# A macaron block: the weights' low halves reloaded behind attention, and the tile table split from the segment ends

## What was changed

Six edits. The low halves of two pieces of expert weights are made on VectorE instead of GpSimd. `slots` is split: `ends` writes the segment ends from the counts, and `slots`, which makes the table of expert tiles, has a place of its own in VectorE's order. In attention's order the places of the last group, then `ends`, then the table come in that sequence; it was table first, places last. The reload of the lows starts behind the last output projection instead of under attention, in four pieces of the gate-up part and four of the down part, each held by a step of the last group's routing. Group 6 of the second FFN has a row buffer of its own (slot 2), and the second round of experts uses slot 0 for its transposed rows. All numbers of `FEED` and `LOOP` are new; in the new order the shared work of group 4 stands behind the last output projection on TensorE.

```diff
-F_SLOT = ((0, 1, 2, 0, 1, 2, 0, 1), (0, 1, 0, 1, 0, 1, 0, 3))
+F_SLOT = ((0, 1, 2, 0, 1, 2, 0, 1), (0, 1, 0, 1, 0, 1, 2, 3))
...
-                put("POOL", row, "lowp", "split", k)
...
+        put("DVE", f"F{NG - 1}", "ends_op", "ends", 1)
         put("DVE", f"F{NG - 1}", "slots", "slots", 1)
...
-LOOP = dict(... wo=2.4477, ... rank=5.2848, place=5.252, ... F7=34.0125, count=4.665, slots=3.7227, ... U4=26.6489)
+LOOP = dict(... wo=3.9443, ... rank=5.9001, place=5.5389, ... F7=35.244, count=150.904, ends_op=53.6842, slots=93.2424, ... U4=32.97)
...
-        XGR, HTR = ([[part(D, F32R).rearrange("p (k t) -> p k t", k=2) for _ in range(2)] for _ in range(2)] for _ in range(2))
-        part = zone(2 * SLOTW, 3 * SLOTW)
+        XGR, HTR = [], []
+        for slot in (2, 0):
+            part = zone(slot * SLOTW, (slot + 1) * SLOTW)
+            for W in (XGR, HTR):
+                W.append([[part(D, F32R).rearrange("p (k t) -> p k t", k=2) for _ in range(2)] for _ in range(2)])
+        part = zone(0, SLOTW)
         YG2 = [part(2 * D) for _ in range(YGD - YGC)] + YG1
...
-            return "dve" if k < 3 or 1 + E // 2 <= k < 1 + E else "pool"
+            return "dve" if k < NP - KD else "pool"
...
             def reload():
-                ready(sp, ("turn", NT - 1))
-                ready(sp, ("ds", NT - B - 1))
-                sp.wait_ge(s_qk, NT)
+                r = f_end(1) - 1
+                ready(sp, ("wo", NT - 1))
                 sp.wait_ge(s_spill, 16 * E)
-                sp.dma_start(LOWR[:, 0:early].bitcast(F32), low_d[:, 0:early]).then_inc(s_back, 16)
-                ready(sp, ("back", NT - 1))
-                sp.wait_ge(s_u, NT - B)
-                for a, n in [(a, early) for a in range(early, E * KD * 2 * HE, early)] + [(E * KD * 2 * HE + e * D, 2 * D) for e in range(0, E, 2)]:
-                    sp.dma_start(LOWR[:, a:a + n].bitcast(F32), low_d[:, a:a + n]).then_inc(s_back, 16)
+                for a in range(0, E * KD * 2 * HE, early):
+                    sp.dma_start(LOWR[:, a:a + early].bitcast(F32), low_d[:, a:a + early]).then_inc(s_back, 16)
+                    if a == 0:
+                        ready(sp, ("xt", r, KD - 1))
+                    if a == early:
+                        ready(sp, ("rout", r))
+                sp.wait_ge(s_hot, 2 * NG)
+                for e in range(0, E, 2):
+                    a = E * KD * 2 * HE + e * D
+                    sp.dma_start(LOWR[:, a:a + 2 * D].bitcast(F32), low_d[:, a:a + 2 * D]).then_inc(s_back, 16)
...
-            def slots(f):
+            def ends(f):
                 t = ready(dve, ("count", f))
                 v.scalar_tensor_tensor(NEI[:, :], t[0:1, 0:E], 1.0, CN[0:1, C_ROW:C_ROW + E], ALU.add, ALU.add).then_inc(s_ends, 1)
+
+            def slots(f):
+                t = PS[at["count", f].bank]
+                settle()
                 v.tensor_scalar(TILES, t[:, 0:E], 63.5, 1.0 / P, ALU.add, ALU.mult).then_inc(free(("count", f)), 1)
```

More of the change, by code:

```diff
@@ L270, in first @@
         put("PE", f"R{NG - 1}", "count", "count", 0, take=[("count", 0)])
+        put("DVE", f"R{NG - 1}", "ends_op", "ends", 0)
         put("DVE", f"R{NG - 1}", "slots", "slots", 0)
@@ L388 @@
 TAIL, TAILS = 0, 3
[L389 to L411, removed]
@@ new lines @@
+FEED = dict(consts=-195.172, sd=-5.0116, tables=-102.361, router_in=-251.927, clear=-328.207, blankp=-183.253, blanks=166.454, wr=-305.813,
+            wrl=-233.41, ld=116.698, K0=-330.84, hi=-42.8123, lowd=33.448, K1=-195.852, K2=-148.355, K3=-83.2691, K4=-24.9059, K5=51.1392, K6=58.1566,
+            K7=115.181, K8=152.789, K9=176.622, K10=161.06, xload=-65.4287, R0=-169.268, stats=-133.258, pow=-65.2661, scale0=-147.462,
+            scale1=-141.752, xt0=-122.661, xt0c=-131.083, xlow0=-53.9132, xt1=-117.425, xt1c=-118.426, xlow1=-51.4284, rout=-89.4811, top=-15.9153,
+            top_tanh=-60.5747, weights=26.1392, rank=-51.7178, place=10.9741, scatter0=109.057, scatter1=74.6957, scatter2=75.3625, scatter3=82.4298,
+            R1=-125.6, R2=-64.3494, R3=7.5686, R4=61.0296, R5=117.093, R6=177.739, R7=244.054, count=-52.5224, ends_op=-9.8785, slots=33.5725,
+            ends=81.3829, unit0=-86.7212, U0=-165.634, unit0a=-96.8245, unit0d=-17.0551, unit1=-55.9325, unit1a=-55.8547, unit1d=9.6529,
+            unit2=-39.6251, unit2a=-33.5322, unit2d=28.7904, unit0p=-20.3244, unit1p=-3.8256, unit2p=2.8756, unit2s=93.1164, unit3p=24.935,
+            unit4p=31.8797, unit5p=48.932, unit5s=139.253, U1=-72.5961, U2=0.935, U3=77.9235, U4=165.578, U5=394.598)
@@ new lines @@
+LOOP = dict(collect=7.8591, weigh=-13.115, sum=-3.5196, combine=-3.3744, statsa=-9.353, bias=7.0118, qk=-0.9315, rope=-1.1919, rope_sum=5.7903,
+            phi_exp=-2.1678, phi=-0.2085, v=0.0035, v_copy=-2.1773, scale_v=6.9802, turn=0.9013, turned=-1.2898, scores=1.066, mask=0.7858,
+            inter=1.3382, values=1.8952, out=-0.4418, state=2.2862, state_copy=-0.0528, state_sum=9.3855, back=2.0449, attend=1.7732, y=2.9927,
+            y_copy=0.7235, wo=3.9443, wo_add=3.5612, a_stats=-4.6497, A0=-1.3103, a_pow=2.7605, a_scale=-5.3301, a_xt0=-1.6608, a_xt0c=-4.336,
+            a_low0=-1.9711, a_xt1=-0.9539, a_xt1c=-3.358, a_low1=-1.4863, beta=0.2908, beta_tanh=-2.2563, beta_decay=0.4044, decay=2.3493,
+            decayed=1.9933, A1=2.338, A2=6.4977, A3=10.4587, A4=14.5056, A5=18.3976, A6=22.4584, A7=26.5304, f_stats=0.2725, F0=6.4908, f_pow=7.5477,
+            f_scale0=-0.5691, f_scale1=-0.5443, xt0=2.7196, xt0c=0.4862, xlow0=2.4417, xt1=2.9005, xt1c=0.5647, xlow1=2.5702, rout=4.0074, top=3.8118,
+            top_tanh=3.3831, weights=5.3405, rank=5.9001, place=5.5389, scatter0=13.4648, scatter1=12.1945, scatter2=13.4464, scatter3=13.0374,
+            F1=10.4104, F2=14.4494, F3=18.3906, F4=22.7191, F5=26.5914, F6=30.9545, F7=35.244, count=150.904, ends_op=53.6842, slots=93.2424,
+            ends=131.449, fill0=11.8156, V6=-22.2646, fill0a=9.7452, fill0d=12.2699, fill1=12.2023, fill1a=12.5252, fill1d=14.911, fill2=15.8035,
+            fill2a=14.428, fill2d=16.3725, fill0p=16.9045, fill1p=17.4298, fill2p=18.0224, fill2s=18.2417, fill3p=20.0882, fill4p=20.363,
+            fill5p=21.0806, fill5s=21.592, V7=-16.6812, unit0=2.8971, U0=7.7116, unit0a=0.4148, unit0d=2.7545, unit1=3.8475, unit1a=1.4813,
+            unit1d=3.5832, unit2=4.1055, unit2a=1.78, unit2d=3.7671, unit0p=5.9163, unit1p=6.224, unit2p=6.2638, unit2s=5.9661, unit3p=6.7976,
+            unit4p=7.1567, unit5p=7.4116, unit5s=7.2817, U1=12.7575, U2=16.7327, U3=24.7381, U4=32.97)
@@ L974, in expert_x @@
                     ready(act, ("g", f, j - 2))
-                a(XGR[j % 2][0][:, :, :], t[:, 0:D].rearrange("p (k t) -> p k t", k=KD), ACT.Copy).then_inc(s_xgh, 1)
+                a(XGR[f][j % 2][0][:, :, :], t[:, 0:D].rearrange("p (k t) -> p k t", k=KD), ACT.Copy).then_inc(s_xgh, 1)
             def expert_up(f, j):
@@ L986, in expert_turn @@
                     ready(act, ("y", f, j - 2))
-                a(HTR[j % 2][0][:, :, :], t[:, 0:D].rearrange("p (k t) -> p k t", k=2), ACT.Copy).then_inc(s_hth, 1)
+                a(HTR[f][j % 2][0][:, :, :], t[:, 0:D].rearrange("p (k t) -> p k t", k=2), ACT.Copy).then_inc(s_hth, 1)
             def expert_down(f, j):
@@ L1219, in expert_x @@
                 t = PS[at["xg", f, j].bank]
-                v.tensor_tensor(XGR[j % 2][1][:, :, :], t[:, 0:D].rearrange("p (k t) -> p k t", k=KD), XGR[j % 2][0][:, :, :].bitcast(F32),
+                v.tensor_tensor(XGR[f][j % 2][1][:, :, :], t[:, 0:D].rearrange("p (k t) -> p k t", k=KD), XGR[f][j % 2][0][:, :, :].bitcast(F32),
                                 ALU.subtract).then_inc(free(("xg", f, j)), 1)
@@ L1237, in expert_turn @@
                 t = PS[at["ht", f, j].bank]
-                v.tensor_tensor(HTR[j % 2][1][:, :, :], t[:, 0:D].rearrange("p (k t) -> p k t", k=2), HTR[j % 2][0][:, :, :].bitcast(F32),
+                v.tensor_tensor(HTR[f][j % 2][1][:, :, :], t[:, 0:D].rearrange("p (k t) -> p k t", k=2), HTR[f][j % 2][0][:, :, :].bitcast(F32),
                                 ALU.subtract).then_inc(free(("ht", f, j)), 1)
@@ L1318, in _ @@
             run(plan, "DVE", {"router": router, "split": split, "stats": stats, "xt_low": xt_low, "top": top, "weights": weights, "gate_up": gate_up,
-                       "shared_add": shared_add, "place": place, "slots": slots, "expert_x": expert_x, "expert_up": expert_up,
+                       "shared_add": shared_add, "place": place, "ends": ends, "slots": slots, "expert_x": expert_x, "expert_up": expert_up,
                        "expert_turn": expert_turn, "combine": combine, "store": store, "tile_stats": tile_stats, "beta_decay": beta_decay, "decay": decay,
@@ L1423, in expert_up @@
                     for a, b in PASSES:
-                        last = mm(t[:, 0:2 * HE], XGR[j % 2][a][:, k, :], EGU[b][:, bass.ds(e, 1), k, :], start=i == 0, stop=i == 3 * KD - 1)
```

(3 more changed lines are left out.)

## What the kernel has to compute

```python
x = x + 0.5 * ffn(layernorm(x), ...)     # x: 4 x 1024 x 256, f32
x = x + attn(layernorm(x), ...)          # 16 heads of 16, decaying linear attention
x = x + 0.5 * ffn(layernorm(x), ...)     # the same weights again

def ffn(xf):                             # 4096 tokens, 8 experts of 176, shared one of 352
    probs = softmax(xf @ gate_w.T)
    weights, indices = top_k(probs, 2); weights /= weights.sum(-1)
    h = silu(xf @ w_gate[e]) * (xf @ w_up[e])
    out = sum over the two chosen e of weights[e] * (h @ w_down[e])
    return out + sigmoid(xf @ shgate_w) * (silu(xf @ shw_gate) * (xf @ shw_up) @ shw_down)

def attn(x):                             # q, k with rope; elu + 1 on both
    S = S * beta_t + phi_k_t v_t^T;  z = z * beta_t + phi_k_t
    y_t = (phi_q_t S) / (phi_q_t z + eps)
    return y @ Wo + bo
```

## The kernel as it stood

| | |
|---|---|
| median of three runs | 978.11 us (976.06 to 979.93) |
| the profiled execution's own time | 972.24 us |
| its span | 970.4 us |
| TensorE matmul busy | 875.4 us (90%) |
| VectorE, GpSimd, ScalarE busy | 646.8, 525.8, 469.6 us |
| mean granted TensorE clock | 0.941 |

### Its profile

One profiled execution on the slowest core, in us unless ns is written; L12 is line 12 of the kernel. 1 busy time (PEld: TensorE's weight loads), 2 busy tenths in 40 slices (PEclk: granted clock), 3 DMA queues, 4 the chain that ended last, 5 costly groups with the idle time before them and its releaser, 6 DMA issues.

```text
span 970.4 us, 24612 instructions
## 1 busy us (share of the span) xinstructions
PE 875.4 (90%) x7406; PEld 749.5 (77%) x7406; DVE 646.8 (67%) x2022; ACT 469.6 (48%) x1220; POOL 525.8 (54%) x724
## 2 busy tenths in 40 slices
PE   4979987999999999999999999999972599999986
PEld 4767766999997668787777777877752599999864
DVE  4776653556653889988877967877653255655487
ACT  4434203666665767757464635452411366666310
POOL 3665662867676864554556553544324477767400
PEclk9989977999999999999999989999985699999988
DMA  7942332564443411101101000101053344444485
GB/s 212 239 144 92 112 122 83 161 220 159 143 133 112 139 35 33 35 24 35 56 13 35 13 34 2 40 13 40 13 193 99 96 132 133 132 132 132 136 281 165
DMA packets 66685, 99.99 MB, mean 103 GB/s; under 512 B 9696, under 2 KB 47552, under 8 KB 66560
## 3 DMA queue, kind: packets, MB, share of 16 engines
q1 hardware_dynamic: 53440, 62.87, 22.1%
q0 software_dynamic: 13120, 35.55, 10.5%
HBM read 50.77 MB, written 47.61 MB: 101 GB/s over the span
## 4 chain that ended last, share of the span: by engine, by line
PE 35%; POOL 10%; issue 9%; DVE 8%; DVEq 2%; DMA 1%; SPq 1%; ACT 1%; POOLq 0%
POOL expert_out L877 8%; PE PSA L1368 6%; PE PSA L1475 5%; PE PSA L1382 5%; PE PSA L1498 3%; PE PSA L1523 3%; PE PSA L1535 3%; POOL YIDX L872 3%; DVEq L1072 2%; PE PSA L1563 2%; DVE X L1249 2%; PE PSA L1336 2%; PE PSA L1489 1%; PE PSA L1351 1%; PE PSA L1546 1%
## 5 line engine op out<-in xcount | busy, mean ns | idle before, releaser
L877 POOL DMA_INDIRECT expert_out<-MEM,YIDX x142 | 148.3, 1045 | 91.0 <-ACT MEM L994 84.2
L1424 PE MATMUL PSA<-EGUh,MEMR 128*128 x568 | 174.6, 349 | 2.4 <-DVE MEMR L1220 1.7
L859 POOL DMA_INDIRECT expert_rows<-MEM,POSU x128 | 128.1, 1001 | 84.6 <-DVE POSU L1193 38.6
L1368 PE MATMUL PSA<-MEMR,SGUh 128*128 128x512 f32 (+1 forms) x384 | 135.3, 419 | 1.3 <-issue 1.3
L1382 PE MATMUL PSA<-SD,MEM 128*128 128x256 f32 (+1 forms) x384 | 112.9, 436 | 15.3 <-DVE MEM L1166 9.0
L1424 PEld LDWEIGHTS PSA<-EGUh,MEMR 128*128 128x128 f32 x568 | 104.4, 190 | 5.0 <-issue 4.2
L1382 PEld LDWEIGHTS PSA<-SD,MEM 128*128 128x128 f32 (+1 forms) x384 | 79.4, 218 | 35.2 <-DVE MEM L1166 10.9
L1220 DVE TENSOR_TENSOR MEMR<-PSA,MEMR 128x256 fp32r<-128x256 f32 x142 | 60.2, 424 | 66.1 <-ACT MEMR L975 64.5
L1424 PE MATMUL PSA<-LOWR,MEMR 128*128 x284 | 92.5, 326 | 0.0
L1368 PEld LDWEIGHTS PSA<-MEMR,SGUh 128*128 128x128 f32 (+1 forms) x384 | 72.5, 189 | 22.3 <-issue 1.9
L1231 DVE TENSOR_TENSOR MEM<-PSA,MEM 128x128 f32<-128x128 f32 x142 | 41.4, 292 | 69.4 <-ACT MEM L981 63.6
(11 more groups left out here) (174 smaller groups left out, 2184.6 us busy)
## 6 DMA issues: line engine op xcount, KB each, us to landing
MEM<-expert_rows SPq DMA_DIRECT2D x142, 129.0 KB
MEM<-expert_out SPq DMA_DIRECT2D x64, 256.0 KB, 2.9
X<-in_L_attn_x SPq DMA_DIRECT2D x8, 512.0 KB, 6.2
out<-X SPq DMA_DIRECT2D x8, 512.0 KB, 3.5
expert_rows<-FILL SPq DMA_DIRECT2D x30, 129.0 KB
expert_lows<-LOWR SPq DMA_DIRECT2D x4, 704.0 KB
LOWR<-expert_lows SPq DMA_DIRECT2D x4, 704.0 KB
expert_out<-MEM,YIDX POOLq DMA_INDIRECT x142
```

What stands on the lines that cost most here:

```text
L859: pool.indirect_dma_start(out=rows_d[n.f], out_offset=bass.IndirectOffsetOnAxis(ap=POSU[:, k, i:i + 1], axis=0), in_=XN[n.xn][:, c, :], in ...
L877: pool.indirect_dma_start(out=y_d[f], out_offset=bass.IndirectOffsetOnAxis(ap=YIDX[:, j % 8:j % 8 + 1], axis=0), in_=YS[j % 3], in_offset= ...
L1368: last = mm(t[0:h, :], SGU[b][:, w, k, j * P:j * P + h], XT[slot][a][:, k, :], start=i == 0, stop=i == 3 * KD - 1)
L1424: last = mm(t[:, 0:2 * HE], XGR[j % 2][a][:, k, :], EGU[b][:, bass.ds(e, 1), k, :], start=i == 0, stop=i == 3 * KD - 1)
```

## Forecast, written ahead of the run

TensorE was taken to bound most of the kernel, with gains only where it stands still, chiefly from attention to the second experts. The sum 8 + 5 + 4 - 2 + 3 = 18 us gave 960 us, range 947 to 975.

## On the chip

New time over old: 0.9693, so faster.

The changed kernel takes 948.15 us (median of ten, 942.38 to 953.19) against 978.95 us before (974.17 to 982.06): a ratio of 0.9693, 95% interval 0.9662 to 0.9724, so 30.8 us or 3.1% faster. The profiled execution of after took 949.03 us with a span of 947.2 us. That of before, at 972.24 us, was quicker than all its ten timed runs, so the two traces differ by only 23.2 us. Ratios and their intervals are taken over fast runs alone, medians and ranges over all runs.

The account below looks back on a forecast made before the run.

Parts of the forecast that it names:

- I count 8, as the last tiles' own chain of operations then binds.: Attention's end: moving group 4's shared work behind the last projection brings that projection forward 14 us at most, counted as 8.
- The early reload's stall goes: 5.: Under attention: the first reload of lows goes with matmuls waiting only on issue; that stall, put at 5 us, goes.
- Places ahead of the table, 4.: Last group's routing: places ahead of the tile table bring its scatters forward by the table's 4.6 us, counted as 4.
- The whole reload in the routing, a charge of 2.: Routing and scatters: the whole reload now falls there, through the same DMA engines, charged as a loss of 2 us.
- The two moved subtractions and the remade order of the first stage I take as 3 less, without a row for it.: First stage: the two moved subtractions and its remade order save 3 us, taken without a profile row.

## Review

### Why the prediction was right in direction and range, and short by 13 us

The forecast was 960 us, 947 to 975; measured were 948.15. It said faster for the stretch where most of the gain arose, but its sum was 18 us where 30.8 came.

**Main cause.** The passage from attention to the second experts became 15.4 us shorter in the traces (457.1 to 441.7 us between the last expert matmul of one FFN and the first of the other). It took two things together: group 4's shared work moved behind the last of the 32 output projections, and a new order of attention around it. With the move taken back in the changed kernel, the kernel took 963.8 us, 15.6 more; with the move made alone in the kernel before, it took 974.9 us, no gain. The new order without the move gained nothing either that can be told from the first stage's gain: with new order and first stage the kernel was at 0.9893 of the time before (0.9826 to 0.9961), with the first stage alone at 0.9899 (0.9855 to 0.9943). The traces agree: the passage takes 457 to 460 us with neither, 455 to 458 with the move in the old order (three traces), 454 with the new order and no move, and 442 to 443 in the three with both.

Where the moved work (the filler) went shows why. In the old order the move frees 9.2 us ahead of the last projection and gives 6.5 back behind it; in the new order it frees 13.9 and gives back 0.1. Behind the projection TensorE goes on with the transposes of the last group, which wait for ScalarE to normalise its rows. They are shown in the kernel before, with the move alone, in the changed kernel without the move, and in the changed kernel:

```profile
729.23 1.94 PE L1336 MATMUL PSA<-CN,MEM 128*128 128x128 f32 x8 [4.60 <-ACT MEM L935]
...
735.01 1.04 PE L1339 MATMUL PSA<-CN,MEM 128*128 128x128 f32 x8
...
721.66 1.94 PE L1348 MATMUL PSA<-CN,MEM 128*128 128x128 f32 x8 [3.29 <-ACT MEM L943]
...
708.08 1.06 PE L1348 MATMUL PSA<-CN,MEM 128*128 128x128 f32 x8 [0.89 <-ACT MEM L943]
```

In the old order they start 6.1 us behind the end of the last projection; with the filler there, the rows are ready before TensorE is, and they start 12.8 us behind it. In the new order they start 12.2 us behind it even without the filler, and 13.1 with it. The filler went into idle time: behind the projection the way is 43.2 us long without it and 43.3 with it, and TensorE idles through 29.3 and 22.1 us of it. The room for it ahead of the transposes came with the new order. By the program's order on TensorE, the router product of group 6 comes after the last projection there, and the scores of five tiles instead of six stand between the 25th and the last projection; VectorE takes the top two of group 6 before the last statistics of the last group. That the router product and the one tile are what makes the difference was read from the order and the traces; no run changed them alone.

**Point by point.**

- *"I count 8, as the last tiles' own chain of operations then binds."* Too small: the move was worth 15.6 us by the medians, 12.7 in the traces. In the old order the 9.2 us that it freed are near the 8, but the chain is not what took the gain there: of the 8.1 us of idle time that were left in the stretch, 1.6 were waits for VectorE and ScalarE and 6.3 waits on issue. Most of the gain went behind the projection, 6.5 us, at a place where the prediction charged nothing. The step that failed is that I read the rest of the remade order as if it stayed the old one. The two tables of numbers were in the diff, and comparing which work stands behind the last projection would have shown the router product of group 6 going there.
- *"The early reload's stall goes: 5."* The wrong cause. The stall went: waits on issue in the stretch of the last seven tiles fell from 5.3 to 1.0 us. But with the first piece of the reload put back early in the changed kernel, the kernel took 949.5 us and its matmuls kept pace; with the whole reload made late in the kernel before (and the move), 5.9 us of such waits stood in the stretch with no reload running. I had taken two things that happened together for cause and effect; that the 5 came near what the stall lost is luck.
- *Places ahead of the table, 4.* Right in kind: with the table first again the kernel took 954.0 us, 5.8 more by the medians. In the traces the way from the last projection to the experts is 3.1 us shorter for it in the new order and 2.1 in the old, so the 4 is somewhat large.
- *The whole reload in the routing, a charge of 2.* Not seen: with the move in the kernel before, making the whole reload late left the way from the last projection to the experts as it was (47.2 and 47.6 us) and the time too (974.9 and 974.1 us). In the changed kernel that way did grow by 4.2 us, but it is as long with the moved work taken back.
- *"The two moved subtractions and the remade order of the first stage I take as 3 less, without a row for it."* Badly mis-sized. The first stage alone took the kernel before from 978.1 to 966.9 us, 11.2 less by the medians and about 10 by the ratio. Its rows could have been read: in the 32 us before the experts of before, TensorE worked 24.6 us at a clock of 0.73, the last 7.6 of them on shared down products that ScalarE had held up, while the first rows came. The timeline of the kernel before, ahead of the first experts:

```profile
147.92 0.60 ACT L967 ACTIVATE MEM<-PSA 128x512 f32<-128x512 f32 x1 [8.03 <-remote]
...
149.55 7.64 PE L1382 MATMUL PSA<-SD,MEM 128*128 128x256 f32 x20 [4.38 <-DVE MEM L1166]
...
152.37 0.39 POOL L872 TENSOR_SCALAR YIDX<-MEM,EJ 128x1 uint32<-128x1 f32 x1 [2.71 <-DMA MEM<-expert_rows]
...
157.03 0.60 PE L1405 MATMUL PSA<-CN,MEM 128*128 128x128 f32 x4
```

  ScalarE's activation waits 8 us, VectorE's product and the 20 matmuls wait for it, and the experts come behind them, 4.7 us after GpSimd took up the first fetched rows (152.37). After, 16 such matmuls start at 142.98, GpSimd takes up the rows at 147.32, and the experts start at 148.23. So 5.0 of the 8.8 us are rows that came earlier (the last scatter starts at 139.46 us, before at 145.93), and 3.8 the down products. Nor is that wait of ScalarE in every trace of the old first stage: in two of five it is short, and TensorE waits 6.8 and 7.3 us for the rows instead. Which of the first stage's edits does it (the order, the lows on VectorE, the places ahead of the table) was not taken apart.

The parts measured alone, 15.6 for the move within the new order, 11.2 for the first stage and 5.8 for the places, make 32.6 us for a measured 30.8. That near match proves little: the parts were taken from different kernels, and the first stage taken out of the changed kernel cost 6.9 us (four runs, 948.95 to 967.91). The measured 948.15 us lies just inside the range, and in part by luck: the move and the first stage were each short by 7 to 8 us in the sum, and the 5 us for the reload, which had the wrong cause, made up for some of it.

### What to carry to other kernels

Moving work out of a dense stretch into idle time pays only where the idle time is long enough: find the next step behind it, see when that step's input is ready (here 6.1 us behind the projection in the old order, 12.2 in the new), and compare it with the length of the work. Look also at what waits in the stretch that the work leaves. A part that costs 15 us when it is taken out of the finished kernel can gain nothing when it alone is put into the old one, so test both ways before one cause is named. And where a diff remakes a whole order, read the order of every stage that it remakes; the stage I left without a row held a third of the gain.

### What the runs showed of the hardware

- Matmuls were held up on issue: in the run with the move and the late reload, 32 short ones take 1.07 us at 692.30 us and 6.8 us (700.5 to 707.3) a little later, while GpSimd's scatters of group 5 were going out. Such waits stand beside those scatters in the kernel before too, and in the changed kernel with the move taken back (3.42 us before one transpose). That the scatters cause it is not shown; in the changed kernel the scatters of group 5 start at 691.62 us, when the last such burst (688.49 us) is over. The Trainium skill (Runtime: NRT & Kernel Launch, Instruction fetch mechanics) says that each engine fetches its instructions through a DMA queue of its own, mostly hidden. Whether a fetch is late here is not shown; against it speaks that the trace of that run has no packet of the queues marked "instruction" between 700 and 712 us, so none that landed when the waits ended.
- The start of the first experts spread over 15 us (147.3 to 162.0) with one order of the first stage, and over 1.3 us with the other. One trace of such a stage is no measure of it.
- Behind the last projection the granted clock was 0.58 before and 0.76 after, as TensorE's share of that way rose from 8.4 of 39.1 us to 21.2 of 43.3; with the move taken back it was 0.63: the filler brought clock as well. While the filler ran (695.0 to 717.0 us) the clock was 0.92, and in the idle time before the experts 0.50, the lower of two levels:

```profile
695.00:717.00 22.00, 20.23 (x105) 16.60 (x103) 12.89 (x62) 5.33 (x13) 13.92 (x16) 0.92 0.45 142
721.10:738.30 17.20, 0.03 (x1) 0.00 (x0) 4.92 (x18) 0.00 (x0) 8.32 (x10) 0.50 0.71 215
```

  The Trainium skill (TensorE: Matmul & The Clock Gate, Part 1) says that an idle engine falls to the lower of two levels, 1.2 of 2.4 GHz; the trace agrees: in 17.2 us with 0.03 us of matmuls the granted clock is 0.50.
